# A two-layer window-attention block: x added by VectorE into the projection's PSUM, one scatter of the pads, and the bias products moved

## What was changed

1. `x_pb` and GpSimd's `add_proj_bias` go, and TensorE's `projection_start` with them. VectorE's `add_x` writes x plus the projection's bias straight into the two banks after the pads' sums, and the projection accumulates on it. `summed` moves to the banks' upper columns, and the third transposed tops move from bank C to bank G.
2. The pads' maxima and sums stand side by side in `pack`, and one scatter of 24 columns, behind the third pair of scores, replaces two of 12; one copy takes them out.
3. v's bias is projected behind the second transposes of the pads instead of ahead of them; fc2's bias ahead of the norm's transposes instead of behind them, each tile after VectorE's `norm_xw` has read its bank.
4. The blank matmuls: before the second pads' transposes 1 becomes 3, before the first scores 6 becomes 5 in layer 0 and 2 in layer 1, the one after the first scatter goes, and the 8 after the projection become 5. The 8 after layer 0's fc2 stay.

```diff
@@ -76,7 +76,8 @@
-FILL_FIRST, FILL_START, FILL_PADS, FILL_STACK, FILL_QUERY, FILL_NORM, FILL_SPLIT = 5, 2, 1, 6, 1, 8, 1
+FILL_FIRST, FILL_START, FILL_PADS, FILL_NORM, FILL_SPLIT = 5, 2, 3, 8, 1
+FILL_STACK, FILL_MLP = (5, 2), 5
@@ -120,7 +121,7 @@
         x1 = sb("x1", [P, TILES, D])
-        proj_bias, x_pb = sb("proj_bias", [P, D]), sb("x_pb", [P, TILES, D])
+        proj_bias = sb("proj_bias", [P, D])
         result = sb("result", [P, TILES, D])
@@ -142,7 +143,8 @@
         pad_top0 = sb("pad_top0", [PADT, HEADS])
-        pack_max, pack_sum = sb("pack_max", [64, HEADS]), sb("pack_sum", [64, HEADS])
+        pack = sb("pack", [64, 2, HEADS])
+        pack_max, pack_sum = pack[:, 0, :], pack[:, 1, :]
         pad_t = sb("pad_t", [P, 2, TILES, HEADS])
@@ -166,14 +168,15 @@
         q_banks, k_banks, rel_banks, v_bank = (E, F), (G, H), (C, DD), A
-        pad_banks, scatter_banks = (B, E), (F, H)
-        pair_scores, key_banks, tops_banks, av_banks = (AB, CD), (E, F, E, F, A, E, F, A, E, F, A, E), (G, G, C), (H, G, F)
-        bias_bank, fold_bank, summed = G, B, (C, DD)
+        pad_banks, scatter_bank = (B, E), F
+        pair_scores, key_banks, tops_banks, av_banks = (AB, CD), (E, F, E, F, A, E, F, A, E, F, A, E), (G, G, G), (H, G, F)
+        bias_bank, fold_bank, summed = G, B, (C[:, TOK:], DD[:, TOK:])
+        both_summed = CD[:, :].rearrange("p (t c) -> p t c", t=TILES)[:, :, TOK:TOK + D]
         norm1_spread = [bank[:, 0:D] for bank in (C, DD)]
...
         pads = [bank[0:PADT, 0:2 * GR].rearrange("p (x k h) -> p x k h", x=GROUPS, h=GH) for bank in pad_banks]
-        pads_qb = scatter_banks[0][0:PADT, 0:HEADS]
-        scattered = [bank[:, TOK:TOK + TILES * HEADS].rearrange("p (a h) -> p a h", h=HEADS) for bank in scatter_banks]
+        pads_qb = scatter_bank[0:PADT, 0:HEADS]
+        scattered = scatter_bank[:, TOK:TOK + 2 * TILES * HEADS].rearrange("p (a j h) -> p a j h", j=2, h=HEADS)
         tops_t = [bank[0:P, 0:TOK] for bank in tops_banks]
@@ -305,8 +308,8 @@
                 pool.memset(v_ones[:, :, :, HD + 1:VW], 0.0).then_inc(s_set, 1)
-                pool.memset(pack_max[:, :], NEG).then_inc(s_set, 1)
-                pool.memset(pack_sum[:, :], 0.0).then_inc(s_set, 1)
+                pool.memset(pack_max, NEG).then_inc(s_set, 1)
+                pool.memset(pack_sum, 0.0).then_inc(s_set, 1)
                 for g in range(QUADS):
@@ -405,12 +408,6 @@
                 pool.tensor_tensor(lo.bitcast(F32R), top[:, :, heads], hi, ALU.subtract).then_inc(s_parts[g], 1)
-
-            def add_proj_bias(l):
-                pool.wait_ge(s_pb, l + 1)
-                pool.wait_ge(s_xc, l)
-                pool.tensor_tensor(x_pb[:, :, :], (x0, x1)[l][:, :, :], proj_bias[:, :].unsqueeze(1)
-                                   .broadcast_to([P, TILES, D]), ALU.add).then_inc(s_xpb, 1)
@@ -427,7 +424,6 @@
                 pads_weigh(l)
-                add_proj_bias(l)
                 top_parts(l, 0)
@@ -501,10 +497,9 @@
-            def pads_out(l, j):
-
-                act.wait_ge(s_scat, 2 * l + j + 1)
-                act.activation(pad_t[:, j, :, :], scattered[j], ACT.Copy).then_inc(s_padt, 1)
+            def pads_out(l):
+                act.wait_ge(s_scat, l + 1)
+                act.activation(pad_t[:, :, :, :].rearrange("p j a h -> p a j h"), scattered, ACT.Copy).then_inc(s_padt, 1)
@@ -559,11 +554,10 @@
                     act.activation(sel[:, :], sel_in, ACT.Copy).then_inc(s_sel, 1)
-                proj_bias_out(l)
                 pads_exp(l)
                 pads_exp2(l)
-                pads_out(l, 0)
-                pads_out(l, 1)
+                proj_bias_out(l)
+                pads_out(l)
                 neg_out(l, 0)
@@ -698,7 +692,7 @@
                 hi, lo = neg_top[g][:, :, 0:QUAD], neg_top[g][:, :, TOP_LO:TOP_LO + QUAD]
-                dve.wait_ge(s_padt, 2 * l + 1)
+                dve.wait_ge(s_padt, l + 1)
                 dve.wait_ge(s_rmax, PAIRS * l + 2 * (g + 1))
@@ -718,13 +712,20 @@
                 dve.wait_ge(s_pfac, l + 1)
-                dve.wait_ge(s_padt, 2 * (l + 1))
+                dve.wait_ge(s_padt, l + 1)
                 dve.tensor_tensor(pad_sum[:, :, :], pad_arg[:, :, :], pad_t[:, 1, :, :], ALU.mult).then_inc(s_padsum, 1)
...
                                   quarter.unsqueeze(1).unsqueeze(1).broadcast_to(spread), ALU.mult).then_inc(s_pparts, 1)
+
+            def add_x(l):
+                dve.wait_ge(s_rmax, PAIRS * (l + 1))
+                dve.wait_ge(s_pb, l + 1)
+                dve.wait_ge(s_xc, l)
+                dve.tensor_tensor(both_summed, (x0, x1)[l][:, :, :], proj_bias[:, :].unsqueeze(1).broadcast_to([P, TILES, D]),
+                                  ALU.add).then_inc(s_xpb, 1)
@@ -775,6 +776,7 @@
                 pad_sums(l)
+                add_x(l)
                 for g in range(QUADS):
@@ -877,15 +879,13 @@
-            def scatter(l, j):
-
-                if j == 0:
-                    pe.wait_ge(s_pt0, l + 1)
-                    pe.wait_ge(s_misc, 16)
-                else:
-                    pe.wait_ge(s_ptot, l + 1)
-                for a in range(TILES):
-                    last = pe.matmul(scattered[j][:, a, :], onehot[:, a * P:(a + 1) * P], (pack_max, pack_sum)[j][0:SPREAD, :],
+            def scatter(l):
+
+                pe.wait_ge(s_pt0, l + 1)
+                pe.wait_ge(s_ptot, l + 1)
+                pe.wait_ge(s_misc, 16)
+                for a in range(TILES):
+                    last = pe.matmul(scattered[:, a, :, :], onehot[:, a * P:(a + 1) * P], pack[0:SPREAD, :, :],
                                      start=True, stop=True)
@@ -923,7 +923,7 @@
                 elif h == 1:
-                    pe.wait_ge(s_padt, 2 * l + 1)
+                    pe.wait_ge(s_padt, l + 1)
                 else:
@@ -944,7 +944,7 @@
                 if g == 1:
-                    pe.wait_ge(s_negt, QUADS * l + 2)
+                    pe.wait_ge(s_negt, QUADS * (l + 1))
                 for c, at, count in ((1, NEAR, TOK), (0, 0, NEAR)):
@@ -965,29 +965,25 @@
                 pe.wait_ge(s_klo, GROUPS * l + 1)
-
                 pe.wait_ge(s_rows[l], 16)
...
-            def projection_start(l):
-
-                pe.wait_ge(s_xpb, l + 1)
-                pe.wait_ge(s_rmax, PAIRS * (l + 1))
-                for a in range(TILES):
-                    pe.matmul(summed[a][:, 0:D], ident[:, :], x_pb[:, a, :], start=True, stop=False)
-
             def projection(l, g):
+                if g == 0:
+
+                    pe.wait_ge(s_xpb, l + 1)
                 pe.wait_ge(s_att, QUADS * l + g + 1)
...
                     last = pe.matmul(summed[a][:, 0:D], att[g][:, a * P:(a + 1) * P], wp[l][:, g, :],
-                                     start=False, stop=(g == QUADS - 1))
+                                     start=False, stop=(g == QUADS - 1), skip_group_check=True)
                     if g == QUADS - 1:
...
                 for a in range(TILES):
+                    pe.wait_ge(n_xw[1], TILES * l + a + 1)
                     pe.matmul(summed[a][:, 0:D], ones[0:1, :], row_vectors[l][0:1, R_FC2 - first_row[l], :], start=False, stop=False, skip_group_check=True)
@@ -1034,18 +1030,16 @@
                 pads_transposes(l, 0)
-                v_bias_projected(l)
...
                 pads_transposes(l, 1)
-                fill(FILL_STACK, H)
+                v_bias_projected(l)
+                fill(FILL_STACK[l], H)
                 by_query(l, 0)
                 by_query(l, 1)
-                scatter(l, 0)
-                fill(FILL_QUERY, H)
                 by_query(l, 2)
-                scatter(l, 1)
+                scatter(l)
                 by_query(l, 3)
@@ -1069,13 +1063,12 @@
                 times_v(l, 2, QUAD - 1, QUAD)
-                projection_start(l)
                 projection(l, 0)
...
                 projection(l, 2)
-                fill(FILL_NORM, H)
+                fill(FILL_MLP, H)
+                fc2_start(l)
                 norm_transposes(1, l)
-                fc2_start(l)
                 for m in range(FC1_AHEAD):
```

## What the kernel has to compute

```python
# per layer, x: (8, 16, 16, 192); 12 heads of 16, windows of 14 x 14, MLP of 768
xn = layer_norm(x, norm1_w, norm1_b)
win = windows(pad(xn, to 28 x 28))              # 4 windows per image, most of three of them padding
q, k, v = split(win @ qkv_w + qkv_b)
attn = (q * HD ** -0.5) @ k.T + rel_h(q) + rel_w(q)
out = softmax(attn) @ v
out = out @ proj_w + proj_b
x = x + unwindow(out)
xn2 = layer_norm(x, norm2_w, norm2_b)
x = x + (gelu(xn2 @ fc1_w + fc1_b) @ fc2_w + fc2_b)
```

## Baseline

| what | value |
|---|---|
| time, median of 3 runs | 108.52 us (106.86 to 109.11) |
| the profiled execution: its time, span of the slowest core | 105.45 us, 103.7 us |
| spans of the eight cores | 101.9 to 103.7 us |
| TensorE (PE) busy, VectorE (DVE), ScalarE (ACT), GpSimd (POOL) | 92%, 58%, 42%, 28% of the span |
| granted TensorE clock, by the page | full in all 40 slices |
| matmuls of blank tiles, L801 | 49, 14.6 us busy |
| chain that ended last | issue 32%, PE 31%, DVE 12%, POOL 9%, DMA 9% |
| layer 0, x_pb brought into the banks (L978) | 39.50, for 0.92 us |
| layer 0, att of the last head group ready (L743) | 40.85, for 0.45 us |

### Its profile

How to read it: one execution, slowest core, us unless ns; L and a number is a source line. 1 busy time by engine, 2 the same in 40 slices (tenths; PEclk the granted TensorE clock), 3 DMA queues, 4 the chain that set the end, 5 groups by cost and what they waited for, 6 DMA issues and landing times.

```text
span 103.7 us, 1911 instructions; the slowest of 8 cores (101.9 to 103.7 us)
## 1 busy us (share of the span) xinstructions
PE 95.5 (92%) x705; PEld 75.3 (73%) x705; DVE 60.6 (58%) x159; ACT 43.1 (42%) x94; POOL 29.2 (28%) x62
## 2 busy tenths in 40 slices
PE   6797999989999999989997899989999999989990
PEld 2446999747798758569982799837698667749980
DVE  2444352569994798679636652548995477662010
ACT  0719461431279554026452282431249546023411
POOL 7459952235160000279302012227110000020000
PEclk9999999999999999999999999999999999999999
DMA  1970479538998996000000029940000000000002
GB/s 48 213 194 14 126 216 265 159 95 252 252 183 211 124 391 232 6 0 0 6 0 3 0 77 281 238 131 0 0 0 0 0 6 0 0 3 0 0 0 76
DMA packets 6785, 9.86 MB, mean 95 GB/s; under 512 B 934, under 2 KB 4439, under 8 KB 6776
## 3 DMA queue, kind: packets, MB, share of 16 engines
q1 hardware_dynamic: 6342, 9.51, 33.9%
q10 hardware_dynamic: 434, 0.24, 1.1%
HBM read 5.76 MB, written 0.20 MB: 57 GB/s over the span
## 4 chain that ended last, share of the span: by engine, by line
issue 32%; PE 31%; DVE 12%; POOL 9%; DMA 9%; ACT 2%; SPq 2%; POOLq 1%; DVEq 0%
PE bank_cd L864 9%; DVE row_max L693 8%; DMA qkv_in<-in_qkv_w 5%; PE bank_cd L1010 4%; PE bank_g L795 4%; DMA q_stack<-rel_lo 3%; PE bank_ab L795 3%; PE bank_e L795 3%; POOL w_hi L342 3%; PE bank_h L795 2%; PE bank_f L795 2%; POOL rel_heads L317 2%; PE bank_h L801 2%; DVE xn L624 2%; PE bank_ab L906 1%
## 5 line engine op out<-in xcount | busy, mean ns | idle before, releaser
L801 PE MATMUL bank_h<-blank 128*128 128x512 bf16 x49 | 14.6, 421 | 1.0 <-DVE blank L745 1.0
L303 POOL TENSOR_TENSOR norm_rstd<-norm_var,minus_half 128x2 f32<-128x2 f32 x4 | 2.8, 700 | 31.9 <-DVE norm_var L611 31.9
L801 PEld LDWEIGHTS bank_h<-blank 128*128 128x128 bf16 x49 | 5.0, 104 | 5.8 <-issue 1.4
L1010 PE MATMUL bank_cd<-w,hid 128*128 128x192 f32 x48 | 8.8, 326 | 0.0
L528 ACT ACTIVATE probs<-bank_e 128x480 f32<-128x480 f32 x10 | 5.7, 571 | 6.7 <-PE bank_e L939 6.7
L464 ACT ACTIVATE xn_hi<-bank_ab 128x256 fp32r<-128x256 f32 x8 | 2.8, 381 | 13.0 <-PE bank_ab L809 13.0
L1010 PEld LDWEIGHTS bank_cd<-w,hid 128*128 128x128 f32 x48 | 7.7, 190 | 0.0
L693 DVE TENSOR_REDUCE row_max<-bank_ab 128x4 f32<-128x1024 f32 x6 | 7.3, 1220 | 0.6 <-PE bank_ab L906 0.6
L693 DVE TENSOR_REDUCE row_max<-bank_cd 128x4 f32<-128x1024 f32 x6 | 7.3, 1212 | 0.0
L658 DVE TENSOR_TENSOR rel_lo<-bank_cd,rel_hi 84x512 fp32r<-84x512 f32 x4 | 2.7, 686 | 6.7 <-ACT rel_hi L493 6.7
L935 PE MATMUL bank_e<-q_stack,k_stack 128*128 128x224 f32 (+1 forms) x20 | 5.5, 297 | 0.0
(11 more groups left out here) (208 smaller groups left out, 253.3 us busy)
## 6 DMA issues: line engine op xcount, KB each, us to landing
w_in<-in_fc_w SPq DMA_DIRECT2D x2, 768.0 KB, 8.4
qkv_in<-in_qkv_w SPq DMA_DIRECT2D x6, 192.0 KB, 7.0
w<-in_fc_w SPq DMA_DIRECT2D x2, 576.0 KB, 10.0
q_stack<-q_hi SPq DMA_DIRECT2D x4, 192.0 KB, 2.8
k_stack<-k_hi SPq DMA_DIRECT2D x4, 192.0 KB, 3.3
q_stack<-rel_hi SPq DMA_DIRECT2D x4, 168.0 KB
q_stack<-rel_lo SPq DMA_DIRECT2D x4, 168.0 KB
wp<-in_proj_w SPq DMA_DIRECT2D x2, 288.0 KB, 5.9
```

Of the source, the lines that this page charges most:

```text
L303: pool.tensor_tensor(norm_rstd[i][:, :], norm_var[i][:, :], minus_half[:, :], ALU.pow).then_inc(n_rstd[i], 1)
L801: pe.matmul(bank[:, :], blank[:, :], blank[:, 0:1].broadcast_to([P, 512]), start=True, stop=True)
L1010: last = pe.matmul(summed[a][:, 0:D], hid[:, m, a * P:(a + 1) * P], w2[l][:, m, :], start=False, stop=(m == MC - 1), skip_group_check=True)
```

## A guess before measuring

It took a chain of short waits between engines to bound the kernel around the change. Terms of +0.25, +0.5, -0.6 and -0.2 summed to -0.05 us, nothing measurable: 108.3 us, range 107.0 to 109.4.

## Measured

Slower: a run takes 1.7% more time than it did.

| | before | after |
|---|---|---|
| median of 22 executions | 107.87 us (105.49 to 109.83) | 108.34 us (107.76 to 110.87) |
| ratio, after to before | | 1.017, 95% interval 1.012 to 1.022 |
| the profiled execution: its time, span of the slowest core | 105.45 us, 103.7 us | 109.64 us, 107.8 us |
| mean granted clock by core, profiled execution | 0.983 to 1.000 | 0.937 to 0.983 |

By the ratio the change makes the kernel 1.7% slower, 1.8 us; the medians of all executions differ by only 0.47 us, because the ratio leaves out disturbed executions, of which the kernel before had more (18 of the 25 that stand beside the first experiments, against 9 of 22).

The account below looks back on a forecast made before the run.

Parts of the forecast that it names:

- four moves of real work: Wait ahead of layer 0's first scores +0.25, one scatter +0.5, fc2's bias -0.6, projection -0.2 us.
- the strongest way to the other side: Fewer dummies drop the clock in a wait; a later stage runs at half rate, about 111 us; over 2% slower 0.05.
- The one scatter delays the first top: Score stage: the copy of maxima and sums must precede the first top; +0.25 us a layer, 0.5 in all.
- fc2's bias in the wait for the norm: Ahead of fc1: bias matmuls moved into the norm's wait give back about 0.3 us a layer, 0.6 in all.
- The projection without the two matmuls of x: Projection: two matmuls with x go, saving about 0.1 us a layer, 0.2 in all.
- VectorE's add: Ahead of the folded sums: the new add, some 0.5 us, falls into VectorE's idle time.
- The first scores of layer 0: Stacking wait: bias products follow the pads, five dummies end near 23.2, so scores may come 0.25 us late.
- In layer 1, forecast 0: Wait ahead of layer 1's first scores: only two dummies there, which fit, so no change.

Follow-up runs that it names:

- the first experiments: The changed kernel with blanks in the score stage (0.991), old order behind the projection (1.000), or both (1.002); the kernel before with 4 blanks a layer fewer (112.13 us).

## Afterwards

### Why the prediction was wrong

The prediction was 108.3 us and no measurable difference, from a sum of -0.05 us over four moves of real work; measured was 1.7% slower (1.012 to 1.022), with a median of 108.34 us. That the median lay so close is luck: the forecast started from 108.52 us, the median of three executions of the kernel before, which over 22 executions was 107.87. A slowdown clear of the noise was not forecast.

**The main cause is TensorE's granted clock.** The change took out blank matmuls (49 became 40) and real ones that stood in waits, and the clock then fell from 2.4 to 1.2 GHz in most cores, once to four times, for about 3.4 us each. Over the 22 executions after, the mean span of a core with no fall was 102.4 us, with one 103.8, with two 105.0, with three 106.3 and with four 108.0: about 1.4 us for each. The kernel's time is that of the slowest of eight cores, so it mostly takes a core with many falls: in each of the 22 executions the slowest core had fallen at least twice, by its mean clock of 0.968 or less. With three blank matmuls put back into the score stage of each layer and nothing else, the changed kernel's median went from 108.34 to 106.78 us, and its ratio to the kernel before from 1.017 to 0.991. With only four blank matmuls a layer taken from the kernel before, it took 112.13 us against 107.71.

**The step that failed is the price of an emptier wait.** The sum had no term for the blank matmuls that were taken out, and so put them at nothing. The fall of the clock was named as the strongest way to the other side, with 111 us and a chance of 0.05 for anything over 2% slower, as if it were rare. It is the usual case: 4 of 176 cores kept their clock after the change. Nor was the clock full throughout before, as the prediction took it from one core: in 25 executions of the kernel before, 145 of 200 cores kept it. The size was too high for one fall: a stage at half rate for two or three us was to cost some 2.7 us, and a fall of 3.4 us costs about 1.4. In the score stage the new gap is small. In the 2 us that end with the start of the third pair of scores, the slowest core's TensorE was busy all the time before, and 1.17 us after, on a core where that pair starts at the same moment. The view by stretches, PE's busy time being the third number, the kernel before:

```profile
23.00:25.00 2.00, 2.00 (x14) 1.56 (x14) 1.80 (x4) 0.43 (x2) 1.64 (x5) 1.00 0.72 178
```

and the kernel after:

```profile
23.00:25.00 2.00, 1.17 (x10) 0.94 (x8) 1.27 (x2) 0.00 (x0) 0.31 (x2) 1.00 0.93 305
```

This holds for all 8 cores and both layers, and 6 of these 16 stages fell after; so the gap makes a fall likelier and does not decide a single one. Behind the norm the difference is smaller still, because fc2's bias products fill most of what the three blanks left. In 4 us from about the start of the norm's statistics, the kernel before:

```profile
42.00:46.00 4.00, 3.62 (x19) 1.84 (x17) 3.05 (x11) 0.71 (x2) 1.89 (x3) 1.00 0.00 0
```

and the kernel after, on a core that fell right behind them, at 46 to 50 us:

```profile
42.00:46.00 4.00, 3.41 (x17) 1.80 (x16) 3.02 (x11) 0.71 (x2) 1.82 (x3) 1.00 0.00 0
```

What follows in the score stage of the slowest core after, behind such a gap of 0.84 us:

```profile
24.46 0.89 PE L906 MATMUL bank_ab<-k_stack,q_stack 128*128 128x256 f32 x4 [0.84 <-DVE row_max L687]
...
26.26 1.22 PE L906 MATMUL bank_cd<-k_stack,q_stack 128*128 128x256 f32 x4
...
31.78 1.23 DVE L687 TENSOR_REDUCE row_max<-bank_cd 128x4 f32<-128x1024 f32 x1 [1.33 <-PE bank_cd L906]
```

A group of four score matmuls takes 1.22 us instead of 0.74, and VectorE, which otherwise sets the pace of the row maxima, waits 1.33 us for scores. TensorE is the bound of the stage for as long as the clock is low.

The Trainium skill, "TensorE: Matmul & The Clock Gate", "Part 1: The HAM clock gate", says that the array has two rates, 1.2 and 2.4 GHz, that the low one is the default, and that activity is what releases it. The traces agree: 1.00 and 0.50 are the levels, and matmuls whose result is never read changed how often the clock fell, from none of 32 stretches to 17 with four a layer left out.

**The terms of the sum, on cores with a full clock.** These were nearly right; the times are differences of starts in the timelines, and the first three are alike in both layers.

- The one scatter delays the first top: forecast +0.25 us a layer. From the start of the second row maximum to the top it is 1.57 us after and 1.31 before: +0.26. The second row maximum before:

```profile
24.98 1.21 DVE L693 TENSOR_REDUCE row_max<-bank_cd 128x4 f32<-128x1024 f32 x1
```

- fc2's bias in the wait for the norm: forecast -0.3 us a layer. From the norm's statistics to fc1 it is 3.64 us after and 3.94 before: -0.30. The norm's statistics before, with fc1 at 46.02:

```profile
42.08 0.69 DVE L605 BATCH_NORM_STATS2 norm_s<-bank_cd 128x6 f32<-128x192 f32 x2 [0.78 <-PE bank_cd L983]
```

- The projection without the two matmuls of x: forecast -0.1 us a layer. From the third turn of the products with v to the norm's statistics it is 2.38 us after and 2.47 before: -0.09. VectorE's add takes 0.56 us. In layer 0 the first turn of the products with v came 0.46 us later behind the third top, and the second turn made it up (-0.48), so the add cost nothing by then, as forecast.
- The first scores of layer 0: forecast +0.25 us, because five blanks would end behind the DMA. They came 3.35 us after the last transfer was issued, 3.34 before, and the first row maximum 4.21 us after it, 4.10 before. Over all eight cores the row maximum came 4.30 us after it against 4.20, which is +0.1 with a spread of 0.6 us among the cores.
- In layer 1, forecast 0, the first row maximum came 4.10 us after the last transfer was issued, 4.22 before, as means of the eight cores. The wait there is for the DMA, and the same time ran from 3.89 to 4.62 us among the cores of the kernel before, so this is not put down to the change.

Added up, the real work from the second row maximum to fc1 took 20.87 us after and 21.03 before on cores with a full clock, in each layer: 0.3 us less in both. Cores with no fall took 102.4 us after and 103.1 before, but of those after there are only four. From fc1 to the next norm nothing changed (7.46 us before, 7.47 after), so what that difference has beyond 0.3 us lies ahead of the scores, where the last transfer of layer 0 was issued anywhere from 18.1 to 19.6 us in the kernel before and from 18.0 to 19.7 after, and is not put down to the change. The clock took back this gain and more. Holding the clock again costs the gain another way: with three blanks put back in the score stage and 8 instead of 5 behind the projection, these end too late for the moved bias (3.98 us from the statistics to fc1), the same stretch takes 21.22 us, and the kernel is where it was, at 0.999 (0.993 to 1.005).

What stays open: why one core falls and another with the same gap does not; where most of the falls of the kernel before lie, since its one profile shows only one ahead of the very end, at 8 to 13 us; why with three blanks in the score stage the falls behind the norm were rarer too (3 of 16 instead of 8); and whether the blanks ahead of the first scores of layer 1, cut from 6 to 2, have a part of their own.

### What to carry to other kernels

Before taking blank or real matmuls out of a wait, look at what TensorE is left with there, not only at whether they end before the wait does; here 0.2 to 0.8 us less work in a wait went with falls, and a fall cost 1.4 us. Read the granted clock of every core and every execution, since the slowest core sets the time and one profiled core with a full clock shows little. And when real work moves out of a wait, put blanks in its place first, then measure the move.

### What the runs showed of the hardware

- The fall can be provoked by one blank matmul of 0.2 us left out in each layer: cores with no fall went from 109 of 152 to 23 of 80, though the time moved by an unclear 0.7%, and the median not at all.
- Whether a given core falls varies: with the changed kernel, the same core kept a full clock in one execution and fell four times in another, and in one execution the falls lay in different stages on different cores. The section "Part 1: The HAM clock gate" of "TensorE: Matmul & The Clock Gate" in the Trainium skill says that the number of matmuls at the low rate at the start of a kernel varies from run to run; in the middle of this kernel a core's share of time at the low rate varies likewise, with mean clocks of 0.936 to 1.000.
- Matmuls that multiply zeros count for the clock: the blank tile is all zeros, and 8 blanks instead of 5 behind the projection, with the three in the score stage in both, took the falls behind the norm from 3 of 16 to none.
- TensorE's busy time did not tell where the clock would fall: behind the norm it was busy 3.41 of 4 us with falls in 8 of 16 stretches, and 3.62 without any; with the bias in its old place and 5 blanks it was busy 2.97 us, with falls in 9 of 16.
